# Turning the edges of a graph attention layer onto partitions, in a one-core Trainium2 kernel

## The edit

Owner and token are assigned anew, and edges lie on partitions. The digits of the keys are taken so that owner c = 4 j + o holds the 32 tokens of column j on partitions 32 o to 32 o + 31. After 16 of the 22 merge rounds the sorted keys of all owners are transposed by PE (`turn_keys`), so that column c of the indices holds the 128 first edges of owner c, one a partition. One gather column an owner: 128 columns, in five blocks of 32, 32, 32, 16 and 16 (`BLOCKS` counts j: 8, 8, 8, 4, 4). Edges beyond an owner's first 128 are packed densely by one-hot matmuls into 7 further columns (`OV`), gathered behind block 1. All gathers wait for the index after round 16 instead of round 5. A SP transfer of 4 parts brings the a_dst of the owners' tokens (`adst_own`, 16 bytes a piece).

`of_node[e, c, l]` says that edge e of owner c goes to its local token l. It is PE's stationary operand for the sums; its transpose `of_slot` gives each edge its a_dst in 32 small matmuls (`edge_adst`). Scores are turned to owner rows by PE, the segment maxima are a forward and a backward scan of 128 elements there, and go back by another transpose; the sums are matmuls straight into the tokens' partitions. No slots are stored and no tails are gathered. `seg`, `per_dst`, `dslot` and ACT's 128 scalings are gone. The histogram has 8 batches of 32 matmuls with a step of 64 bytes (`OHC` = 64). Gates and output run over tokens j 0 to 23, then 24 to 31, on DVE alone.

The new engine orders, and the new functions that matter (cut):

```diff
-OHC = 128
+OHC = 64
-PARTS = (0, 112, 152, SLOTS)
-OUT_PARTS = (0, 11, 21, NC)
+SLOTT = 128
+OV = 7
+OVN = OV * P
+BLOCKS = ((0, 8), (8, 16), (16, 24), (24, 28), (28, 32))
+OVER_BEHIND = 1
+CHUNKS = ((0, 24), (24, 32))
+    AT_RECV, AT_FLAGS, AT_SELECT, AT_ADST, AT_RESETS = 2, 5, 7, 10, 11
+    AT_OF_SLOT = (6, 7, 8, 9)
 # SP
+        for o in range(4):
+            sp.dma_start(adst_own[o:P:4, :, :], node_rows.rearrange(...)[o][:, :, HF + HEADS:ROW])
+        for n, (a, b) in enumerate(CHUNKS):
+            sp.wait_ge(out_ready, n + 1)
+            sp.dma_start(out[0, :, a:b, :], outt[:, a:b, :]).then_inc(out_stored, 16)
+        sp.wait_ge(out_stored, 16 * len(CHUNKS))
         sp.wait_ge(flag_ready, 1)
         with sp.If(sp.value_load(flag[0:1, 0:1], min_val=0, max_val=1) > 0):
 # POOL, after the constants
+        g.iota(number_n, ...); g.tensor_copy(iota_n, number_n); g.tensor_copy(ident_h, ...)
+        pool.wait_ge(idx_ready, 1)
+        for n in range(len(BLOCKS)):
+            for c in range(*span(n)):
+                g.indirect_dma_start(out=gath[:, c, :], in_=node_rows[:, :], in_offset=... idx[:, c:c + 1])
+            if n == OVER_BEHIND:
+                pool.wait_ge(idx_ready, 2)
+                ... 7 more
-        pool.wait_ge(slots_stored, 16 * (len(PARTS) - 1))
-        for j in range(NC):
-            g.indirect_dma_start(out=agg_in[:, j, :], in_=slot_rows[:, :], ...)
 # PE, behind the expert products
+        over_rows()
+        histogram(0); histogram(1); turn_scores(0)
+        histogram(2); turn_maxima(0); turn_scores(1)
+        histogram(3); sum_edges(0); turn_maxima(1); turn_over_scores()
+        histogram(4); sum_edges(1); turn_over_maxima()
+        histogram(5); sum_over()
+        histogram(6); histogram(7); turn_scores(2)
+        ... per_key, turn_maxima(2), missing, sum_edges(2)
+        turn_scores(3); turn_maxima(3); sum_edges(3)
+        turn_scores(4); turn_maxima(4); sum_edges(4)
+        def sum_edges(n):
+            for j in range(a, b):
+                p_.matmul(bank[...][...4 * ROW], of_node[:, P * j:P * j + P], gath[:, 4 * j:4 * j + 4, :])
+        def sum_over():
+            for n in range(OV):
+                for q in range(2):
+                    p_.matmul(bank[q][:, 0:NC * ROW // 2], over_part[:, n], spread[n % 5][:, 16 * q:16 * q + 16, :])
 # DVE, behind the merge
+        for n in range(4):
+            v.tensor_tensor(of_node[:, 1024 * n:1024 * n + 1024], wide(turned_i[...], NC), iota_j, ALU.is_equal)
+        ... over_sel, rs, counts
         compact(clamped, ccand, CH3, NCH3, TAKE3, between=between_sweeps)   # now only over_choice, at n == 2
+        onehots(0); over_places()
+        onehots(1); edges_scores(0)
+        onehots(2); edges_maxima(0); edges_scores(1)
+        onehots(3); edges_payload(0); edges_maxima(1); over_scores()
+        onehots(4); over_maxima(); edges_payload(1); edges_sums(0)
+        onehots(5); over_payload(); edges_sums(1)
+        onehots(6); over_spread()
+        onehots(7)
+        edges_scores(2); hist_counts(); edges_maxima(2); hist_keys(); edges_payload(2)
+        own_part(); edges_sums(2); own_sums()
+        edges_scores(3); edges_maxima(3); edges_payload(3); edges_sums(3)
+        chunk_gates(*CHUNKS[0]); chunk_output(*CHUNKS[0], out_ready)
+        edges_scores(4); edges_maxima(4); edges_payload(4); edges_sums(4)
+        chunk_gates(*CHUNKS[1]); chunk_output(*CHUNKS[1], out_ready)
+        def hist_counts():
+            dve.wait_ge(hist_used, OHB)
+            ...
```

More of the change, by code:

```diff
@@ L19 @@
 from contextlib import ExitStack
+from itertools import count
 import concourse.bass as bass
@@ L459, in _ @@
                 .then_inc(gen_back, 16)
[L460 to L466, removed]
+            sp.wait_ge(gen_out_ready, 1)
+            sp.dma_start(out[0, :, :, :], outt).then_inc(out_stored, 16)
+            sp.wait_ge(out_stored, 16 * len(CHUNKS) + 16)
     @block.gpsimd
@@ L569, in _ @@
[L569 to L576, removed]
@@ L765, in copy_y, with copy_last @@
             a_.activation(yexp[:, e, 8 * b:8 * b + 8, :], v3(bank[3][:, :], E), ACT.Copy).then_inc(y_copied, 1)
[L767 to L782, removed]
+        def copy_last():
+            act.wait_ge(recv_turned, 2)
+            a_.activation(last_t[:, :], last_ps, ACT.Copy).then_inc(last_copied, 1)
@@ new lines, in copy_of_slot, with spread_adst @@
+        def copy_of_slot(g):
+            act.wait_ge(of_node_turned, g + 1)
+            a_.activation(of_slot[:, 512 * g:512 * g + 512], bank[6 + g % 2][:, :], ACT.Copy).then_inc(of_slot_copied, 1)
+        def spread_adst():
+            act.wait_ge(room_consts, 1)
+            act.wait_ge(rows_ready, 1)
+            for o in range(4):
+                part = slice(NC * o, NC * o + NC)
+                a_.activation(adst_block[part, :, o, :], rows[part, :, HF + HEADS:ROW], ACT.Copy).then_inc(adst_ready, 1)
@@ L1003, in histogram, with turn_keys, turn_flags @@
             mm.then_inc(hist_used, 1)
+        def turn_keys():
+            pe.wait_ge(recv_sorted, 1)
+            pe.wait_ge(keys_taken, SHOWS)
+            p_.transpose(key_ps, recv[:, 0:SLOTT], ident[:, :]).then_inc(recv_turned, 1)
+        def turn_flags():
+            pe.wait_ge(flags_ready, 1)
+            pe.wait_ge(room_consts, 2)
+            p_.transpose(last_ps, last[:, :], ident[:, :])
+            p_.matmul(start_ps, below[:, :], excess[:, 0:1], start=True, stop=True).then_inc(recv_turned, 1)
@@ new lines, in turn_scores, with turn_maxima @@
+        def turn_scores(n):
+            a, b = span(n)
+            g, part = rows_of(n)
+            pe.wait_ge(scored, n + 1)
+            if n == 0:
+                pe.wait_ge(adst_copied, 1)
+            p_.matmul(score_ps[part, :], e_edge[n % 2][:, 0:4 * (b - a)], ident[:, :], start=True, stop=True,
+                      skip_group_check=True).then_inc(scores_turned, 1)
+        def turn_maxima(n):
+            a, b = span(n)
+            g, part = rows_of(n)
+            pe.wait_ge(max_ready, n + 1)
+            p_.transpose(max_ps[:, 0:4 * (b - a)], seg_max[n % 2][part, :], ident[part, part]).then_inc(max_turned, 1)
@@ L1481, in _ @@
+        def between_sweeps(n):
+            if n == 2:
+                over_choice()
         dve.wait_ge(normed, len(groups))
```

997 lines of the change are left out of this document (683 added, 314 removed).

## The computation

```python
h = (x_flat @ W_gat).reshape(M, 4, 4)                  # M = 4096 tokens, 4 heads x 4 experts
a_src = (h * att_src).sum(-1); a_dst = (h * att_dst).sum(-1)
e = leaky_relu(a_src[src] + a_dst[dst], 0.2)           # per edge and head
ee = exp(e - segment_max(e, dst)[dst])
alpha = ee / (segment_sum(ee, dst)[dst] + 1e-16)
agg = segment_sum(h[src] * alpha[:, :, None], dst) + b_gat
scores = layernorm(agg, ln_gamma, ln_beta).mean over heads   # then top 2 of 4, softmax
out = sum over experts e of gate[e] * (gelu(x @ W1[e] + b1[e]) @ W2[e] + b2[e])
x = x + out
```

## The kernel as it stood

| | |
|---|---|
| median of 3 runs | 499.11 us (498.53 to 500.05) |
| the profiled execution | 501.24 us; its span (first to last instruction) 499.4 us |
| busy, of the span | PE 238.6 (48%), PE weight loads 142.7, DVE 392.1 (79%), ACT 151.8, POOL 273.2 us |
| chain that ended last | DVE 34%, POOL 30%, PE 19%, issue 12% |

### Its profile

One profiled execution on the slowest core, in us unless ns is written; L12 is line 12 of the kernel. 1 busy time (PEld: TensorE's weight loads), 2 busy tenths in 40 slices (PEclk: granted clock), 3 DMA queues, 4 the chain that ended last, 5 costly groups with the idle time before them and its releaser, 6 DMA issues.

```text
span 499.4 us, 3990 instructions
## 1 busy us (share of the span) xinstructions
PE 238.6 (48%) x1096; PEld 142.7 (29%) x1096; DVE 392.1 (79%) x952; ACT 151.8 (30%) x297; POOL 273.2 (55%) x271
## 2 busy tenths in 40 slices
PE   0038669989593679205655410290390008980000
PEld 0024337769160453101211100170260006760000
DVE  7999998565969899999999999749600898017996
ACT  1485564531201227149977950000000000001100
POOL 6469982900100005777777777767777537760191
PEclk9999999989666558857769575555555555555555
DMA  8980000100000000111111111111411211100002
GB/s 311 220 154 0 2 1 33 31 1 1 1 0 0 1 32 7 10 11 12 10 10 11 11 11 10 10 9 21 108 11 10 47 27 10 10 10 1 0 0 84
DMA packets 26781, 15.58 MB, mean 31 GB/s; under 512 B 22019, under 2 KB 25094, under 8 KB 26246
## 3 DMA queue, kind: packets, MB, share of 16 engines
q1 hardware_dynamic: 20614, 12.94, 9.7%
q0 software_dynamic: 6144, 2.37, 6.2%
HBM read 11.30 MB, written 4.00 MB: 31 GB/s over the span
## 4 chain that ended last, share of the span: by engine, by line
DVE 34%; POOL 30%; PE 19%; issue 12%; DMA 2%; ACT 1%; POOLq 0%; DVEq 0%; SPq 0%; ACTq 0%
POOL stage_c L566 30%; PE bank L1001 7%; DVE stage_c L1378 4%; PE bank L866 3%; DVE xin L1800 2%; PE bank L828 2%; DVE stage_b L1796 2%; DVE stats L1056 2%; DVE stage_a L1514 2%; DVE xn L1113 2%; DVE stats L1061 1%; PE bank L856 1%; PE bank L936 1%; PE bank L904 1%; DMA xin<-in_x 1%
## 5 line engine op out<-in xcount | busy, mean ns | idle before, releaser
L566 POOL DMA_INDIRECT stage_c<-node_rows,senti x160 | 154.4, 965 | 113.6 <-DVE senti L1421 63.5
L1001 PE MATMUL bank<-stage_a 128*128 128x128 bf16 x256 | 65.3, 436 | 88.5 <-DVE stage_a L1514 88.5
L1001 PEld LDWEIGHTS bank<-stage_a 128*128 128x128 bf16 x256 | 45.2, 178 | 108.3 <-DVE stage_a L1514 89.6
L773 ACT ACTIVATE stage_a<-stage_a,rows 128x176 f32<-128x176 bf16 x128 | 43.9, 447 | 24.5 <-DVE stage_a L1447 17.6
L976 PE MATMUL bank<-xnT,late_w 64*128 64x512 f32 x64 | 25.4, 882 | 50.8 <-ACT hid L753 39.6
L1378 DVE MAX8 stage_c<-bank 128x8 f32<-128x192 f32 x128 | 37.6, 351 | 11.4 <-PE bank L936 11.1
L582 POOL DMA_INDIRECT stage_c<-slot_rows,taili x32 | 30.2, 944 | 21.8 <-DMA slot_rows<-stage_c 12.3
L1478 DVE TENSOR_REDUCE dslot<-stage_a 128x176 f32<-128x5632 f32 x4 | 38.7, 9668 | 0.0
L1514 DVE TENSOR_TENSOR stage_a<-bank,bdc 128x8192 bf16<-128x8192 bf16 x8 | 34.9, 4417 | 0.1
L936 PE MATMUL bank<-stage_c,owner_w 128*128 128x192 bf16 x128 | 25.0, 296 | 19.8 <-DVE stage_c L1378 19.6
L528 POOL TENSOR_TENSOR stage_a<-stage_a,stats 128x1024 f32<-128x1024 f32 (+1 forms) x11 | 21.7, 2002 | 23.1 <-DVE stats L1148 11.8
(11 more groups left out here) (312 smaller groups left out, 613.4 us busy)
## 6 DMA issues: line engine op xcount, KB each, us to landing
stage_a<-in_pp SPq DMA_DIRECT2D x8, 512.0 KB, 7.6
stage_c<-node_rows,senti POOLq DMA_INDIRECT x160, 2.4
stage_c<-in_edges SPq DMA_DIRECT2D x2, 1024.0 KB, 9.5
slot_rows<-stage_c SPq DMA_DIRECT2D x1, 1344.0 KB, 4.8
xin<-in_x SPq DMA_DIRECT2D x1, 1024.0 KB, 6.4
out<-xin SPq DMA_DIRECT2D x2, 352.0 KB, 2.7
stage_c<-slot_rows,taili POOLq DMA_INDIRECT x32, 2.4
slot_rows<-stage_c SPq DMA_DIRECT2D x1, 480.0 KB, 2.5
```

What stands on the lines that cost most here:

```text
L566: g.indirect_dma_start(out=gath[:, l, :], out_offset=None, in_=node_rows[:, :], in_offset=bass.IndirectOffsetOnAxis(ap=locali[:, 2, l:l + ...
L773: ins = a_.activation(segd[:, h % 2, j, :], seg[:, j, :], ACT.Copy, scale=rows[:, j, HF + HEADS + h:HF + HEADS + h + 1])
L1001: mm = p_.matmul(pair_ps, high[:, :, c], low[:, :, c], start=(b == 0 and c == 0), stop=(b == OHB - 1 and c == PAIRS - 1))
```

## Expected

Gathers to 397, one-hots and histogram to 446, gates and output to 499.4 lay in a row. PE's chain to 375.0 plus DVE's serial terms gave 459.6 of span, written 459; own range 448 to 470, wide range 425 to 482.

## On the chip

New time over old: 0.877, so faster.

The changed kernel takes 438.0 us, median of 4 runs (436.89 to 438.96), against 499.23 for the kernel before on the same chip (498.53 to 500.05). The ratio is 0.877, with a 95% interval of 0.8752 to 0.8789. The profiled execution took 438.96 with a span of 437.2, so the forecast's 459.6 of span is 22.4 too long. The direction is the forecast one; 438.0 lies outside the forecast's own range (448 to 470) and inside the wide one that covers rivals 1 to 3 (425 to 482). The course is the forecast one: gathers off the end, TensorE's chain in their place, then VectorE alone.

A forecast was written before the change was run, and what follows sets the result against it.

The forecast's parts named there:

- TensorE's chain: PE from 278.2 to 375.0: histogram 65.3, `sum_over` 12.7, edge sums, overflow, turns and a wait, sum 96.7 us.
- rival 1: PE runs faster at full clock, DVE alone sets the pace: 427 us, or 446 with only fp32 products fast; chance 0.27.
- up to the first one-hots: DVE's work before the one-hots: old instructions and `dslot` sums out, small new ones in; start moves from 312.67 to 273.8.
- the tail: DVE behind the histogram, one dependent chain of counts, blocks, gates, output and end, from 375.0 to 459.6 of span.
- the tail gathers save nothing by themselves: Last of 32 tail gathers issued at 446.00, but DVE asked for it only at about 450.8, so removal alone gains nothing.
- Gathers: POOL's gathers: first at 204.6, 135 instead of 160 at 1.249 us each, last landed at 375.6 against 397.
- I take no effect: Histogram stride falling from 128 to 64 bytes was taken not to change the 0.255 us a matmul.
- from below: Lower bound for the histogram's stride effect: a matmul at twice the clock, 0.13 us, saves 32 us.
- the branch and the copies: In the end term: SP's branch ahead of the output, 1.2 us, and POOL's new copies near 130 us, 1.0.
- Rival 2: The gathers still end last: needs a pitch of 1.65 us; at the worst pitch seen the end is 470; chance 0.05.
- rival 3: More on the chain than counted, such as engine hops and overflow scans of 896 elements: 465 to 485 us; chance 0.13.
- Rival 4: Histogram reads get worse at 64 bytes: slower than before above 0.41 us a matmul, 509 us at 0.45; chance 0.04.

The follow-up runs named there:

- the version with the digit inside: Changed kernel with one-hots laid out digit inside, edge outside, so histogram matmuls read 128 contiguous values; DVE writes from a doubled list: 420.53 us (ratio 0.8424).

## Looking back

### Why the prediction was right, and where its sizes were off

- **The number held by width**: 438.0 misses the forecast's own range by 10 us. It lies in the wide range only because that range also covers rival 1, a TensorE that runs the histogram at twice the clock, and this did not happen (below). The time came to lie there because nearly every term had been taken too large: 3.6 us up to the first one-hots, 6.9 on TensorE's chain and 12.2 in the tail, all the same way. The path was foreseen; that the range held was in part luck.
- **The path was right**: rows [2] and [6] said that gathers, one-hots and histogram lay in a row, and the forecast that TensorE's chain takes the gathers' place is borne out by the runs without histogram and with more gathers. It also held that the tail gathers save nothing by themselves; the runs say 0, and 40.9 together with the histogram's move.
- **Gathers**: first at 203.95 for 204.6. The last was issued at 378.81, about 381 landed, for 375.6: the pitch was 174.86 / 134 = 1.305, not 1.249, since the undisturbed tails were taken as the pattern. It cost nothing, as none of them was on the path.
- **Up to the first one-hots**: 270.19 for 273.8, 3.6 too long, over sums of small new instructions.
- **TensorE's chain**: 274.73 to 364.6 is 89.9, for 96.8. Of the 6.9, the histogram is 5.2 (60.1 for 65.3): the step "I take no effect" was wrong, and so was the end that it set "from below". The 0.13 there was the price of a faster clock; the price of a contiguous read at the slow clock, 0.11, is lower still, and the row that spoke for it, 178 ns against 115 for weight loads, had been put to no use. `sum_over` came to 11.6 for 12.7, with four slow and ten fast products as taken; overflow scores 2.0 for 3.5, as the clock rose meanwhile; the way back 6.1 for 3.4, since each of the 14 tiny fp32 products (28 records, 4 columns wide) cost 0.43, not 0.24.
- **The tail**: 72.4 for 84.6, the largest miss, 12.2. Counts and block 2 13.7 for 16.6, blocks 3 and 4 6.4 each for 7.5, gates 14.8 and 8.7 for 16.8 and 10.7, output 18.5 for 19.5, end 4.0 for 6.0. For the gates, 0.19 fixed in each of 40 instructions was too much: the two chunks give (14.8 - 8.7) / 16 = 0.38 by token column and 5.6 fixed, against 7.6. All eight terms of this part of the sum came out below the forecast, and they lie in a row, so the misses add up; the branch and the copies (2.2 together) left no mark that could be found.
- **Rival 1** named a faster chain by the clock. In windows of the changed kernel the clock did rise behind the fp32 products, and it was worth nothing to the histogram:

```profile
314.00:321.00 7.00, 7.00 (x33) 4.53 (x32) 6.48 (x7) 0.85 (x3) 5.48 (x6) 0.90 0.09 8
331.00:338.00 7.00, 7.00 (x32) 4.60 (x32) 6.64 (x9) 0.87 (x3) 5.20 (x6) 0.50 0.11 10
```

  These are two batches of the same form, one at a mean clock of 0.90, mostly 2.4 GHz, and one at 1.2 GHz: 7.54 and 7.55 us. The step sets the pace of these strided matmuls, not the clock. (The rival's own sum had a slip too: 345 and the tail of 84.6 make 429.6 of span, not 427.)
- **Rival 2** fell with the 14 gathers more, and **rival 3** with the sum: the chain came out shorter, not longer, and the only term dearer by more than 1 us was the overflow's way back, by 2.7.
- **Rival 4** fell with the sign turned: the smaller step was better. The Trainium skill (SBUF — State Buffer, the note on cachelines) says that each access to another line pays. The trace agrees: 0.23 against 0.11. That both strides then pay alike, as the prediction had it from there, is not borne out: 0.255 and 0.232 with the same layout.

### What to carry to other kernels

When two chains end within a few microseconds of each other, an edit to one measures as nothing; find both in the trace before judging either. Price a strided matmul against a contiguous one of the same shape and clock, and ask the engine that writes the operand whether it can write the other layout at the same rate: here that was worth 17.5 us. When a transfer leaves the end of the path, look at what then runs alone: 72 of 437 us are now one engine in a row, and the next microsecond lies there.

### What the runs showed of the hardware that was not expected

- 128 x 128 bf16 products read at steps of 64 bytes take 0.23 us, and they do so at either clock level; contiguous ones take 0.11 at 1.2 GHz and 0.06 at 2.4 GHz.
- The clock did not rise behind strided products, and it did behind contiguous ones. Windows in which the second or third one-hot batch is multiplied, in the changed kernel and in the version with the digit inside:

```profile
286.00:293.00 7.00, 7.00 (x33) 4.61 (x32) 4.26 (x2) 0.00 (x0) 5.47 (x6) 0.50 0.11 11
```

```profile
286.00:292.00 6.00, 3.31 (x42) 2.83 (x39) 5.93 (x7) 0.00 (x0) 4.57 (x5) 0.91 0.11 13
```

  In the run with contiguous operands the first batch alone, 274.51 to 278.11 with 13.11 us of idle time before it, was followed by a granted clock of 1.00 (279 to 282); in the changed kernel it stayed at 0.50 behind the first batch, twice as long.
- Under strided products a risen clock fell back. In the changed kernel it stood at 1.00 at the end of `sum_over`, and then:

```profile
350.00:355.00 5.00, 5.00 (x24) 3.27 (x23) 0.00 (x0) 0.81 (x1) 3.78 (x5) 0.88 0.11 10
355.00:364.00 9.00, 9.00 (x41) 5.84 (x40) 0.00 (x0) 0.00 (x0) 6.87 (x8) 0.50 0.10 12
```

  TensorE was busy all through both. Whether contiguous products would have held it is not shown: in the version with the digit inside the last 64 were over in 3.74 us. Why strided ones let it fall was not tested.
- At a step of 128 bytes, two operands 64 bytes apart are read in 0.220 us, 16 KB apart in 0.255; at 64 bytes the distance makes next to nothing (0.232 and 0.234).
